# The sums of squares move from in front of the first hop to a place between its first and second tile

### Which function is being tuned?

```python
# first layer, x: [16, 512, 256], adj: [16, 512, 512]
h = relu(hypergraph_conv(x, adj, W1, b1))            # [16, 512, 512]
h = layer_norm(h, gamma, beta)                       # mean and variance over 512 hidden columns
y = hypergraph_conv(h, adj, W2, b2)
x = _layernorm(x + (y + x))

# second layer
Xw = x @ Wv + bv
e = leaky_relu(sj[:, None, :] + si[:, :, None] + ab[0], 0.2)
alpha = adj * exp(e)
T = alpha / (sum(alpha, -1, keepdims=True) + 1e-12)
H = x @ Wk[0] + T @ (x @ Wk[1]) + T @ (T @ (x @ Wk[2])) + biases   # as the kernel groups it
x = _layernorm(x + relu(H))
```

### What was edited?

`first_hop` takes the tiles that it is to compute. In every body, tile 0 of the hop is issued first, then the sums of squares where there is a first layer, then tiles 1 to 3. The semaphores and their counts, and the work of the other engines, stay as they are.

```diff
-            def first_hop(r):
+            def first_hop(r, tiles=range(NT)):
 
                 eng.wait_ge(z2_lo_ready, 4 * (r + 1))
-                for t in range(NT):
+                for t in tiles:
                     if t in z10_banks(r):
 
                         eng.wait_ge(z0_ready, 4 * r + z10_banks(r).index(t) + 1)
@@
                 z10_product(r, 3)
+                first_hop(r, (0,))
                 if first_layer:
                     sum_squares(s)
-                first_hop(r)
+                first_hop(r, range(1, NT))
                 if first_layer:
                     gather2(s)
                     last_hop_product(r, 0)
```

### Where does the old version spend its time?

One profiled execution on the slowest core, in us unless ns is written; L12 is line 12 of the kernel. 1 busy time (PEld: TensorE's weight loads), 2 busy tenths in 40 slices (PEclk: granted clock), 3 DMA queues, 4 the chain that ended last, 5 costly groups with the idle time before them and its releaser, 6 DMA issues.

```text
span 853.0 us, 15825 instructions
## 1 busy us (share of the span) xinstructions
PE 818.8 (96%) x6016; PEld 773.5 (91%) x6016; DVE 680.7 (80%) x1681; ACT 495.6 (58%) x1039; POOL 189.4 (22%) x156
## 2 busy tenths in 40 slices
PE   6889999999999999999999999999999999999975
PEld 5779999989999998999989999998999999899964
DVE  4875988878798887879888787888878788887774
ACT  3547457393764739376483837738384673847452
POOL 2420223221122322112232212223221222321101
PEclk9989999999999999999999999999999999999998
DMA  9043061605115150521515042151604416100001
GB/s 278 13 82 42 11 90 50 100 4 128 19 51 100 50 100 1 124 27 50 100 50 100 1 116 34 50 99 50 100 2 109 40 51 99 47 4 1 26 1 49
DMA packets 145451, 52.26 MB, mean 61 GB/s; under 512 B 118240, under 2 KB 136800, under 8 KB 145376
## 3 DMA queue, kind: packets, MB, share of 16 engines
q1 hardware_dynamic: 143520, 49.17, 29.0%
q10 hardware_dynamic: 1856, 2.10, 0.7%
HBM read 42.87 MB, written 8.39 MB: 60 GB/s over the span
## 4 chain that ended last, share of the span: by engine, by line
PE 81%; ACT 9%; POOL 4%; DVE 3%; issue 2%; DMA 1%; ACTq 0%; POOLq 0%; DVEq 0%
PE ps L1107 74%; POOL square_sum L431 4%; ACT square L602 2%; PE ps L1179 2%; PE ps L1204 2%; ACT expo L557 2%; PE ps L1150 2%; ACT att_hi L568 1%; ACT expo L562 1%; ACT hid_hi L589 1%; PE ps L1225 1%; DMA adj_sb<-in_adj_dram 1%; ACT hid L591 1%; ACT z L581 0%; PE ps L1120 0%
## 5 line engine op out<-in xcount | busy, mean ns | idle before, releaser
L517 ACT ACTIVATE X_pair<-resid,shift,rstd 128x256 f32<-128x256 f32 x32 | 17.5, 594 | 148.8 <-POOL shift L442 148.8
L440 POOL TENSOR_TENSOR rstd<-var_eps,minus_half 128x4 f32<-128x4 f32 x16 | 30.4, 1901 | 260.1 <-DVE var_eps L874 260.1
L1107 PE MATMUL ps<-edge_hi,incT 128*128 128x256 f32 (+1 forms) x512 | 84.5, 287 | 0.8 <-DVE edge_lo L800 0.7
L1107 PE MATMUL ps<-node_hi,inc 128*128 128x256 f32 (+1 forms) x512 | 83.5, 285 | 1.7 <-ACT node_hi L607 1.7
L1107 PE MATMUL ps<-node_lo,inc 128*128 128x256 f32 x512 | 82.0, 282 | 0.0
L1107 PE MATMUL ps<-edge_lo,incT 128*128 128x256 f32 x512 | 81.7, 281 | 0.0
L693 DVE TENSOR_TENSOR att_lo<-expo,att_hi 128x512 fp32r<-128x512 f32 x64 | 73.5, 1187 | 4.2 <-ACT att_hi L568 3.6
L1107 PEld LDWEIGHTS ps<-node_hi,inc 128*128 128x128 f32 x512 | 70.5, 191 | 2.3 <-ACT node_hi L607 2.1
L1107 PEld LDWEIGHTS ps<-edge_hi,incT 128*128 128x128 f32 x512 | 70.5, 191 | 1.7 <-issue 0.9
L1107 PEld LDWEIGHTS ps<-node_lo,inc 128*128 128x128 f32 x512 | 70.6, 191 | 0.2 <-DVE node_lo L693 0.2
L1107 PEld LDWEIGHTS ps<-edge_lo,incT 128*128 128x128 f32 x512 | 70.0, 190 | 0.4 <-DVE edge_lo L808 0.2
(11 more groups left out here) (148 smaller groups left out, 2185.8 us busy)
## 6 DMA issues: line engine op xcount, KB each, us to landing
adj_sb<-in_adj_dram SPq DMA_DIRECT2D x16, 1024.0 KB, 5.5
adj_blocks<-in_adj_dram SPq DMA_DIRECT2D x56, 256.0 KB, 7.1
x_sb<-in_x_dram SPq DMA_DIRECT2D x16, 512.0 KB, 4.9
out_dram<-out_sb SPq DMA_DIRECT2D x16, 512.0 KB, 3.2
adjT<-in_L_gnn_W_dram ACTq DMA_DIRECT2D x2, 512.0 KB, 8.0
X_pair<-in_L_gnn_Wk_dram ACTq DMA_DIRECT2D x1, 768.0 KB, 10.8
z<-in_L_gnn_Wv_dram ACTq DMA_DIRECT2D x1, 256.0 KB, 11.4
z<-in_L_gnn_aw_dram SPq DMA_DIRECT2D x1, 256.0 KB, 6.3
```

The source lines that it names most:

```text
L440: eng.tensor_tensor(rstd0[:, :], var_eps0[:, :], minus_half[:, :], ALU.pow).then_inc(rstd0_ready, 1)
L517: eng.activation(X[:, t, :], resid[:, t, :], ACT.Identity, bias=shift0[:, t:t + 1], scale=rstd0[:, t:t + 1]).then_inc(X_ready, 1)
L1107: last = eng.matmul(dst[:, 0:width], stationary, moving, start=(n == 0), stop=(n == len(terms) - 1))
```

### How fast was the old version?

| | |
|---|---|
| time, median of 3 runs | 857.2 us (855.16 to 859.32) |
| profiled execution, own time | 854.75 us |
| its span | 853.0 us |
| TensorE matmul busy | 818.8 us (96%) |
| VectorE busy | 680.7 us (80%) |
| ScalarE busy | 495.6 us (58%) |
| GpSimd busy | 189.4 us (22%) |
| mean granted TensorE clock | 0.991 of full speed |
| chain that ended last, by engine | PE 81%; ACT 9%; POOL 4%; DVE 3%; issue 2%; DMA 1% |

### What was expected?

The prediction took TensorE to bound the kernel: 857.2 us plus 15.8 us for the sums in 15 bodies plus 1 us for losses gives 874 us, range 867 to 883.

### Faster or slower?

Run time went up by 1.3%.

| | before | after |
|---|---|---|
| time, median of 4 runs each | 858.26 us (855.16 to 859.41) | 868.86 us (867.9 to 871.59) |
| ratio after to before | | 1.0134, 95% interval 1.0096 to 1.0172 |
| profiled execution, own time | 854.75 us | 868.1 us |
| its span | 853.0 us | 866.3 us |

The move made the kernel slower, by 10.6 us between the medians. The timeline of the kernel after shows the place of the change, in the columns of the rows of before; the first lines end with the last product before the hop.

The account below looks back on a forecast made before the run.

Parts of the forecast that it names:

- The name "issue": Gap of 0.26 us between the sums and the hop, booked as issue; claimed to hide a wait for VectorE.
- 1.05 us for each of 15 bodies: Sums queued behind the hop's tile 0: claimed to put 1.05 us on the path of each body, 15.8 us in all.
- 1 us for losses behind it: Allowance of 1 us in all for losses at the gather or in the work of VectorE behind it.
- The estimate that the gather's operands come just in time: At the gather: operands come about 0.95 us later relative to TensorE, still just in time; perhaps a few tenths lost a body.
- 0.49 us until GpSimd's last addition releases the sums: In front of the sums: claimed TensorE idle 0.49 us per body, removable only if the hop's first tile can start earlier.
- the way to 846 us: Rival at the hop's start: 0.26 us is TensorE's own issue; both gaps vanish, 11 us saved; chance of faster 0.04.

### Why was the prediction right?

**The main cause.** The time grew because the sums of squares left a wait that hid them and went to a place where TensorE always has work ready (a full queue). The hop's first tile overwrites a PSUM bank that VectorE must first have read, in the second of four additions. With the sums in front of the hop or behind its first tile, the hop's first weight load starts 0.81 to 0.82 us after the first of these additions. From the end of the last product to the hop's first matmul it is 1.30 us before and 1.32 us after. Before, the sums ran in that time; after, it is empty, and the sums add 0.90 us behind tile 0. A body takes 51.04 us instead of 50.13, and 15 bodies give 13.7 us. With three of the four sums left out in front of the hop the kernel took 858.2 us against 857.75, and the 0.66 us by which their row shrank turned into empty time: there they were free. With the first two additions put earlier on VectorE the changed kernel fell from 868.86 to 852.5 us, and the empty time from 1.31 to 0.07 us: it was a wait for them.

**The name "issue" was read rightly.** The prediction took the 0.26 us behind the sums, which the profile books as issue, for a wait for VectorE, because the second addition ended 0.08 us before the hop's load in two bodies (by its own figures 0.07 in one of them: the first two additions take 0.74 us from 491.33, so the second ends at 492.07 and not at 492.05). When the hop was made to start with the tile that needs the first addition only, it started 0.33 us sooner. When the additions came earlier, the gap went. The Trainium skill, page "Perfetto Trace Analysis", section "Per-instruction lifecycle: what the profiler-reported window actually captures", says that the time in which a semaphore update spreads lies outside the window that the profile reports. The 0.07 to 0.08 us between the end of the addition and the load, before, after and in the kernel with the early additions, agree with that.

**The size was put too high.** The forecast growth was 16.8 us: 1.05 us for each of 15 bodies, the duration of the sums' matmul row, and 1 us for losses behind it. Measured were 10.6 us between the medians. In the full queue the eight loads and matmuls took 0.90 us: their row starts while the matmuls in front are still ending, and the next loads start before the last sum has ended. That makes 13.5 us instead of 15.8. The 1 us of losses did not come. The remaining 3 us or so fit the scatter with the clock: runs at equal granted clock show a growth of 14 to 15 us. The growth of 1.3% is clear of the scatter but small; the forecast 874 us, too, was only 2.0% above 857.2.

**The estimate that the gather's operands come just in time held, with nothing to spare.** VectorE waited 1.94 us for the sums, the norm started 2.5 us after the hop's first load instead of 0.5, and yet TensorE went from the hop into the gather without idle time. The last of the gather's low operands, whose row of four begins at 505.15 and takes 1.42 us, is ready at 506.57, and its weight load, the fourth of the row that begins at 506.28, starts at about 506.64. In the kernel before the same margin was 1.24 us (ready at 497.52, loaded at about 498.76). The 0.07 us that are left are no more than the time that lies between the end of an addition and the load behind it where TensorE does wait. By these rows, an estimate, a norm delayed by another tenth of a microsecond would have begun to cost time.

**One step was wrong: what could be won.** The prediction said that TensorE is idle 0.49 us until GpSimd's last addition releases the sums. That number stands on the row of weight loads. The matmul row of the product in front, in the kernel before, is

```profile
490.24 0.63 PE L1107 MATMUL ps<-wk_lo,XT_hi 128*128 128x512 f32 x2
```

It ends at 490.87 and the sums start at 490.90, so the matmul engine was idle 0.03 us; one body earlier, 0.05 us (440.73 to 440.78). Therefore the way to 846 us, for which 0.49 and 0.26 us were counted in 15 bodies, did not exist in that size. With the additions early, it is 0.97 us from the end of the product to the hop's first matmul, instead of 1.30, when the sums stand in front of the hop; when they stand between its tiles, it is 0.07 us, and 0.90 us for the sums. Both save 0.33 us a body, 5 us in all, and the kernels took 853.03 and 852.5 us against 857.75, where a difference of 3 us between the two had been expected.

**Why VectorE came so late.** The last low part of the attention, which stands in front of the additions, ran beside GpSimd's last addition of squares. In the kernel after these rows show it (the first is that of GpSimd's addition alone, the second that of the low part alone):

```profile
496.30 1.56 POOL L431 TENSOR_TENSOR square_sum<-square_sum,square 128x512 f32<-128x512 f32 x1
```

```profile
496.63 1.78 DVE L693 TENSOR_TENSOR att_lo<-expo,att_hi 128x512 fp32r<-128x512 f32 x1
```

The low part took 1.78 us and ended 0.55 us behind GpSimd's addition; in the kernel before it took 1.78 us as well. With the first two additions of VectorE in front of it, it started 0.11 us before GpSimd's addition ended (487.87 + 1.57 = 489.44) and took 0.68 us. So in the kernel before, GpSimd's last addition releases the sums and, it seems, also holds the operation behind which the hop's release stands. The Trainium skill, page "SBUF — State Buffer", section "SBUF: two separate sides", says that a VectorE operation with two SBUF inputs and a GpSimd operation that reads SBUF take turns at a shared pair of ports: the one that starts first holds it for the whole instruction, and the other is blocked. The trace agrees with that for this pair of operations, which both read two tensors in SBUF; no run had the two apart with all else kept, so the mechanism is argued and not shown.

### What carries over to other kernels?

Before moving work on the engine that bounds a kernel, look for what releases the instruction behind it: work that stands in a wait is free there (1.05 us of sums here) and costs time where the engine is never short of work (0.90 us), and the chain of waits can name it as part of the path all the same. Compare the end of every operation that the next instruction waits for with its start; if one of them ends a constant few hundredths of a microsecond before it in several bodies, it is the first suspect, whatever the profile calls the gap, and moving that operation earlier is the test. Here the lever was three lines of order on another engine, which gave 4.7 us, and with it the place of the sums no longer mattered.

### What was not expected of the hardware?

- The idle time of the weight loads in front of an operation is not the idle time of TensorE: 0.48 us on one row and 0.03 us on the other in the same body, behind matmuls of 512 columns, whose loads end at 490.43 while they themselves end at 490.87.
- The same 128x512 subtraction on VectorE took 0.68 us, or 1.78 us when it ran beside an addition on GpSimd.
- Runs of one kernel spread over 6.7 us (852.2 to 858.93) along the mean granted TensorE clock (0.994 to 0.985), though in the stretch from 90 to 790 us every profiled kernel had a granted clock of 1.00. Two executions show where the time goes: the kernel before at 0.991 (854.75 us) and the one with three of the four sums left out at 0.986 (858.19 us). Up to the first sum it is 40.9 and 41.7 us, from there to the last sum 751.5 and 751.4 us, and from the last sum to the end of the span 60.6 and 63.3 us; between 800 and 830 us the granted clock was 1.00 in the one and 0.89 in the other. A comparison of medians of four runs missed a quarter of what the trace and the runs at equal clock show.
